# Gathering the last column of every chunk on GpSimd instead of by SyncE's row transfers

### What does this kernel compute?

```python
edge_index = jnp.stack([src, dst])          # edges sorted by dst
h = jnp.maximum(_layernorm(x, axis=-1), 0.0)
x = x + _L0_gnn_ref(h, edge_index, edge_type_8, ...)   # two RGAT convolutions
...
out_j = xw[etype, src]                       # the gather
attn = ex / (denom[dst] + 1e-16)             # ex: softmax numerators over dst
agg = segment_sum(attn[:, :, None] * out_j, dst)
...
h_prime = segment_sum(h[src] * attention[:, None], tgt)        # L1: GAT
node_repr = segment_sum(xw[etypes, src] * norm, dst)           # L2: RGCN
message = relu(node_feats[edge_index[1]] + edge_feats)         # L3: GINE
message_reduce = segment_sum(message, edge_index[0])
```

### What was edited?

GpSimd's loop goes over all 62 columns; SyncE's row transfers, the lists, their loads, stores and arithmetic, and the waits for them are taken out. SyncE's loop still stores the zeros into `h_edge`, once per chunk, after `idx_ready`.

```diff
@@ SyncE, start
-            for j in range(2):
-                of = slice(j * P, (j + 1) * P)
-                sp.dma_start(list_src[:, of],
-                             a["src"].rearrange("(p c j) -> c p j", p=P, c=CH)[:, :, J - 2 + j]).then_inc(loaded, 16)
-                sp.dma_start(list_type[:, of],
-                             a["edge_type_8"].rearrange("(p c j) -> c p j", p=P, c=CH)[:, :, J - 2 + j]).then_inc(loaded, 16)
-            indices = [sp.alloc_register(f"row{k}") for k in range(RUN)]
             sp.wait_ge(dst_ready, 1)
             sp.dma_start(dst_f.rearrange("(p s) k -> p (s k)", p=P), dst_v).then_inc(idx_dram, 16)
             sp.dma_start(sub_last, sub_v).then_inc(idx_dram, 16)
-            sp.wait_ge(lists_ready, 1)
-            sp.dma_start(row_lists[0:CH, :], row_list[:, :]).then_inc(lists_out, 16)
...
@@ SyncE, every chunk
-                        sp.dma_start(row_list[b:b + 1, mine[0]:mine[1]],
-                                     row_lists[bass.ds(i * 2 + (CH * ROW_KIND[l] + b), 1),
-                                               mine[0]:mine[1]]).then_inc(list_in[b], 16)
-                    for b in range(2):
-                        sp.wait_ge(idx_ready, i * 2 + ((CH + 2) * l + b + 1))
+                        sp.wait_ge(idx_ready, i * 2 + (b + ((CH + 2) * l + 1)))
                         sp.sem_inc(chunk_begun, 1)
-                        sp.wait_ge(list_in[b], i * 16 + 16 * (CH // 2 * l + 1))
-                        sp.sem_inc(chunk_begun, 1)
-                        for k0 in range(mine[0], mine[1], RUN):
-                            n = min(RUN, mine[1] - k0)
-                            sp.load(indices[0:n], row_list[b:b + 1, k0:k0 + n])
-                            for k, row in enumerate([sp.snap(r) for r in indices[0:n]]):
-                                sp.dma_start(row_place(l, b, k0 + k),
-                                             row_bytes(l, row)).then_inc(rows_in[b][row_group(k0 + k)], 16)
...
@@ GpSimd, every chunk
-                        for j in range(gathered_columns(l)):
+                        for j in range(J):
                             gather(G[:, b, 1 + j, :], tables[l], idx[:, b, j:j + 1], gathered[l][b])
@@ VectorE, start
-            dve.wait_ge(loaded, 16 * 9)
-            done(stt(out=list_type, in0=list_src, scalar=float(REL), in1=list_type, op0=ALU.mult, op1=ALU.add))
...
+            dve.wait_ge(loaded, 16 * 5)
@@ VectorE, every chunk
-                            dve.wait_ge(gathered[l][b], i * (16 * gathered_columns(l)) + 16 * gathered_columns(l))
-                            for part, (lo, hi) in enumerate(ROW_GROUPS):
-                                dve.wait_ge(rows_in[b][part], i * (16 * (hi - lo)) + 16 * (hi - lo))
+                            dve.wait_ge(gathered[l][b], i * (16 * J) + 16 * J)
```

More of the change, by code:

```diff
@@ L65 @@
 PF = D // PIECES
[L66 to L70, removed]
 QUARTERS = 4
@@ L147, in build @@
         src_ends = dram("src_ends", (2, NP))
-        row_lists = dram("row_lists", (3 * CH, ROWS), I32)
         X = sb("X", [P, NT, D])
@@ L171, in build @@
         edge0 = sb("edge0", [P, 1])
-        row_list = sb("row_list", [CH, ROWS], I32)
         iota_r = sb("iota_r", [P, REL])
@@ L335, in build @@
         low_in = [sem(f"low_in{k}") for k in range(2)]
[L336 to L339, removed]
         dst_ready = sem("dst_ready")
@@ L507, in piece @@
             return slice(q * PF, (q + 1) * PF)
[L509 to L524, removed]
         block = ctx.enter_context(nc.Block())
@@ L554, in _ @@
             sp.dma_start(sub_last, sub_v).then_inc(idx_dram, 16)
-            sp.wait_ge(lists_ready, 1)
-            sp.dma_start(row_lists[0:CH, :], row_list[:, :]).then_inc(lists_out, 16)
-            sp.dma_start(row_lists[CH:2 * CH, :], list_src).then_inc(lists_out, 16)
-            sp.dma_start(row_lists[2 * CH:3 * CH, :], list_type).then_inc(lists_out, 16)
             for l in LAYERS:
@@ L627, in _ @@
                     sp.wait_ge(stored[q], 16 * TURNS * (l + 1))
-                if l == CONV1:
-                    sp.wait_ge(lists_out, 48)
-                mine = (P, ROWS)
+                he = h_edge.rearrange("(p j) k -> p (j k)", p=P)
+                w = J * D // QUARTERS
                 with sp.Fori(0, CH // 2) as i:
                     for b in range(2):
-                        sp.dma_start(row_list[b:b + 1, mine[0]:mine[1]],
-                                     row_lists[bass.ds(i * 2 + (CH * ROW_KIND[l] + b), 1),
-                                               mine[0]:mine[1]]).then_inc(list_in[b], 16)
-                    for b in range(2):
-                        sp.wait_ge(idx_ready, i * 2 + ((CH + 2) * l + b + 1))
-                        sp.sem_inc(chunk_begun, 1)
-                        sp.wait_ge(list_in[b], i * 16 + 16 * (CH // 2 * l + 1))
-                        sp.sem_inc(chunk_begun, 1)
-                        for k0 in range(mine[0], mine[1], RUN):
-                            n = min(RUN, mine[1] - k0)
-                            sp.load(indices[0:n], row_list[b:b + 1, k0:k0 + n])
-                            for k, row in enumerate([sp.snap(r) for r in indices[0:n]]):
-                                sp.dma_start(row_place(l, b, k0 + k),
-                                             row_bytes(l, row)).then_inc(rows_in[b][row_group(k0 + k)], 16)
-                        he = h_edge.rearrange("(p j) k -> p (j k)", p=P)
-                        w = J * D // QUARTERS
+                        sp.wait_ge(idx_ready, i * 2 + (b + ((CH + 2) * l + 1)))
+                        sp.sem_inc(chunk_begun, 1)
                         sp.dma_start(he[:, bass.ds(i * (2 * J * D) + (b * J * D + l * w), w)], zeros_d[:, 0:w]).then_inc(big_zero, 16)
@@ L1757, in _ @@
                 nth = l
[L1758 to L1761, removed]
                 if l == RGCN:
```

### What did one profiled run look like?

One profiled execution on the slowest core, in us unless ns is written; L12 is line 12 of the kernel. 1 busy time (PEld: TensorE's weight loads), 2 busy tenths in 40 slices (PEclk: granted clock), 3 DMA queues, 4 the chain that ended last, 5 costly groups with the idle time before them and its releaser, 6 DMA issues.

```text
span 22671.2 us, 176459 instructions
## 1 busy us (share of the span) xinstructions
PE 5317.0 (23%) x30665; PEld 3878.0 (17%) x30665; DVE 10613.1 (47%) x9483; ACT 5424.3 (24%) x4707; POOL 16445.2 (73%) x17069
## 2 busy tenths in 40 slices
PE   2000000020000001222222266666662222222201
PEld 1000000010000001222222255555551000000001
DVE  2444444324444443565666568888884111111166
ACT  1222222222222221111111132222221111111175
POOL 6777777677777776777777667777776777777733
PEclk9999999999999999666666655555555666666655
DMA  6333333333333332222222232222222222222164
GB/s 198 80 77 82 77 82 76 80 96 77 82 77 82 76 77 48 61 64 60 61 63 61 60 92 59 62 59 59 62 59 69 78 76 76 77 83 76 66 237 160
DMA packets 818099, 1838.52 MB, mean 81 GB/s; under 512 B 396681, under 2 KB 431205, under 8 KB 762825
## 3 DMA queue, kind: packets, MB, share of 16 engines
q0 software_dynamic: 544128, 569.36, 13.8%
q10 hardware_dynamic: 88736, 721.35, 8.1%
q1 hardware_dynamic: 184489, 541.60, 7.0%
HBM read 1007.48 MB, written 929.23 MB: 85 GB/s over the span
## 4 chain that ended last, share of the span: by engine, by line
POOL 66%; issue 23%; PE 4%; DVE 3%; DMA 3%; ACT 1%; ACTq 0%; SPq 0%; POOLq 0%; DVEq 0%
POOL region L682 54%; POOL by_src L772 11%; DMA region<-by_src 2%; PE ps L1240 1%; DVE region L1575 1%; POOL q_rel L743 1%; PE ps L1201 1%; PE ps L1242 1%; PE ps L1203 1%; DVE region L1604 1%; POOL h_edge L755 0%; POOL q_one L743 0%; DMA by_src<-region,idx 0%; ACTq L828 0%; PE ps L1283 0%
## 5 line engine op out<-in xcount | busy, mean ns | idle before, releaser
L682 POOL DMA_INDIRECT region<-table,idx x12688 | 12002.3, 946 | 3940.3 <-issue 3879.7
L772 POOL DMA_INDIRECT by_src<-region,idx x3224 | 3131.7, 971 | 1008.9 <-issue 998.0
L1991 DVE TENSOR_TENSOR region<-ps,region 128x248 f32<-128x248 f32 (+1 forms) x156 | 74.4, 477 | 3916.0 <-DMA region<-table,idx 2500.6
L1249 PE MATMUL ps<-ident,region 128*68 128x128 f32 (+1 forms) x3 | 1.3, 444 | 7997.0 <-DVE region L2054 7997.0
L1808 DVE TENSOR_TENSOR region<-ps,region 128x2048 bf16<-128x2048 f32 x833 | 1845.7, 2216 | 14.9 <-DVE region L1802 8.2
L899 ACT COPY region<-region 128x4216 f32<-128x4216 f32 (+1 forms) x156 | 1182.3, 7579 | 2478.3 <-DVE region L2037 2478.3
L1145 PE MATMUL ps<-region 98*128 98x128 f32 x6448 | 1658.3, 438 | 323.6 <-DVEq L1874 192.9
L1570 DVE CAST region<-src 128x62 f32 (+1 forms) x52 | 11.6, 224 | 3473.5 <-DMA by_src<-region,idx 3473.4
L1240 PE MATMUL ps<-region,ident 128*128 128x512 f32 (+1 forms) x832 | 809.4, 1062 | 3151.9 <-DVE region L1575 3151.9
L1145 PEld LDWEIGHTS ps<-region 98*128 98x128 f32 x6448 | 1456.4, 330 | 411.3 <-DVEq L1874 270.1
L1946 DVE TENSOR_TENSOR_SCAN region<-region,ps 128x1008 f32<-128x1008 f32 x624 | 1382.9, 2244 | 10.7
(11 more groups left out here) (294 smaller groups left out, 16221.0 us busy)
## 6 DMA issues: line engine op xcount, KB each, us to landing
sums<-region ACTq DMA_DIRECT2D x104, 2232.0 KB
region<-table SPq DMA_DIRECT2D x13312, 0.3 KB
sums<-region ACTq DMA_DIRECT2D x104, 1984.0 KB, 11.1
region<-table,idx POOLq DMA_INDIRECT x12688
region<-table SPq DMA_DIRECT2D x6656, 0.3 KB
region<-table SPq DMA_DIRECT2D x6656, 0.2 KB
sums<-region ACTq DMA_DIRECT2D x52, 2046.0 KB
region<-by_src SPq DMA_DIRECT2D x52, 2015.0 KB, 9.6
```

The source lines that it names most:

```text
L682: pool.indirect_dma_start(out=to, out_offset=None, in_=table, in_offset=bass.IndirectOffsetOnAxis(ap=index, axis=0)).then_inc(s, 16)
L772: pool.indirect_dma_start(out=by_src, out_offset=bass.IndirectOffsetOnAxis(ap=idx[:, b, j:j + 1], axis=0), in_=MSG[:, b, j, :], in_offset= ...
```

### How long did it take before?

| what | value |
|---|---|
| time, median of 3 | 22,627.18 us (22,624.99 to 22,628.49) |
| the profiled execution | 22,672.98 us, span 22,671.2 us |
| GpSimd (POOL) busy | 16,445.2 us, 73% of the span |
| VectorE (DVE) busy | 10,613.1 us, 47% |
| ScalarE (ACT) busy | 5,424.3 us, 24% |
| TensorE (PE) busy | 5,317.0 us, 23% |
| share of the chain that ended last | POOL 66%, issue 23%, PE 4%, DVE 3%, DMA 3% |
| row transfers issued by SyncE | 26,624 of 0.2 to 0.3 KB |

### What was predicted before the run?

GpSimd's back-to-back gathers were taken to bound the four changed layers, at a pitch of about 1.252 us. Sum: 22,627 + 260 (added gathers) − 18 (earlier start) = 22,869 us, between 22,840 and 22,895.

### Did it help?

The edit cost 1.1% of the run time.

The changed kernel took 22,870.5 us (median of 6, 22,864.1 to 22,873.4) against 22,627.6 us (22,625.0 to 22,630.7) for the kernel before: ratio 1.0107, 95% interval 1.0094 to 1.012, which is 243 us slower. Executions of one kernel fell into groups some 40 us apart (the traced one of the changed kernel took 22,911.4 us, that of the kernel before 22,673.0), so only differences to the kernel before within a group are used: 243 us in the timed runs, 238.5 us between the two traced spans.

The account below looks back on a forecast made before the run.

Parts of the forecast that it names:

- 208 × 1.252 = 260 us: GpSimd's table gathers in the four layers: one more gather in each of 208 chunks, wholly on the path, adds 260 us.
- Freeing SyncE: SyncE's row transfers in the chunks: off GpSimd's path, as SyncE waits about 16 us a chunk; removing them frees a waiting engine.
- The start: SyncE's list loads before the first searches: without them the store and the table work behind it come about 18 us sooner.
- The way to a faster kernel: SyncE's 26,624 transfers slow GpSimd's gathers; without them pitch falls 21 ns or more, giving 270 us, 22,600 us; chance faster 0.02.

### Why was the prediction right?

The forecast was 22,869 us, between 22,840 and 22,895; the kernel took 22,870.5 us.

**The main cause: 208 more gathers on the engine that set the pace.** GpSimd sends one gather of 128 rows after another, 946 ns busy and 306 ns of issue, in both kernels, and waits for an index only 60 us in all four layers. Each gather added to it moves the end by its whole pitch: 208 × 1.252 = 260 us was the term. In the traces the 208 added 255.9 us to GpSimd's gathers. With 200 of them taken out again the changed kernel fell by 251.1 us, to 8 us under the kernel before, which is 1.256 us for one.

**Freeing SyncE was worth next to nothing in the chunks.** The forecast read this from SyncE's own waits: about 16 us in nearly every chunk, for VectorE's next indices. Its 128 row transfers of a chunk took 52.8 us in the trace of the kernel before, where GpSimd's 61 gathers took 76.4 us:

```profile
2307.13 52.82 SPq L645 DMA_DIRECT2D region<-table  x128
```

After the change SyncE waits 12,336 us longer, and the table's gathers have the same mean to the nanosecond. With SyncE's rows sent to a spare place while GpSimd gathered every column, the kernel stayed 263.5 us over the kernel before: the cost is having the column on GpSimd, whatever SyncE does.

**The start gave back 15 us, forecast as 18.** The loads of the row lists stood ahead of the store that is read by GpSimd's first gathers, those of the searches for each node's edges. The forecast let the store, and the table behind it, come 18 us sooner. Without the loads the store was issued at 25.93 us and no longer at 49.10, and the first gather of the searches started at 31.75 us and no longer at 55.20, 23 us sooner. Not all of it reached the layers: the first 98 gathers of the searches took 1,083 ns on average in place of 1,022, and the next 98 took 1,024 in place of 1,008, so the table's first gather came 15.2 us sooner. With the lists alone put back, unused, the kernel was 255 us over the kernel before instead of 243, and the table's first gather came at 452.2 us instead of 439.3. The other 2.3 us came back only with the row transfers as well, when it started at 454.5 us; what they are is not shown. The term was right in its mechanism and 3 us too large.

**The way to a faster kernel was real and too small.** For the change to gain, SyncE's 26,624 small transfers had to be slowing each of GpSimd's gathers; the forecast put this at 21 ns or more, for a time of 22,600 us. The forecast set this aside because the searches' gathers, with no such transfers beside them, take 1,008 to 1,022 ns. These means are raised by a few long gathers; the median is 947 ns, in the same trace the same as that of the table's gathers beside the transfers. The slowing measured 0.4 ns: 16,143.3 us of gathers beside transfers to the spare place and 16,138.1 us without them. From the kernel before to the changed one the pitch fell by 0.3 ns, some 4 us in all. Left out of the sum, these about make up for the 3 us by which the start was taken too large, so the sum came out closer than its terms, which is luck.

The Trainium skill, "DMA: Bandwidth & Descriptors", section "Issuing engines are not separate DMA queues", says that starting DMAs on several engines at once saves only the issuing sequencer's time, "which is usually small relative to the DMA itself". The first half fits these traces: apart from the start, what the change cost is GpSimd's time to send 208 more gathers. Whether that time is small beside the DMA itself no trace here shows, as none gives the landing of the table's gathers; but it is the time that counts in this kernel: 1.25 us for 128 rows of 0.2 to 0.3 KB, back to back, sets the pace of the four layers. The Trainium skill, "Perfetto Trace Analysis", section "DMA Optimizations", says that balancing DMAs across the engines that can start them may help where descriptor generation is the bottleneck. This case agrees: one column of 62 on SyncE was worth 243 us.

### What carries over to other kernels?

Where one engine sends small indirect DMAs back to back, with only issue between them, the price of one more is its pitch, busy time and issue gap together, times the count; here it held to 2%. SyncE waited in nearly every turn of the loop and gave next to nothing back when it was relieved, so the work moved from it to the pacing engine was a loss, however clumsy it had looked (128 transfers for one). Look at what the removed work did at the start as well: strided loads of lists stood ahead of a store that the first stage waited for.

### What did the runs show that was not expected?

GpSimd does not take the same time for a gather in every execution of one kernel. The changed kernel without its last column ran once in 22,622.1 us and nine times between 22,660.1 and 22,665.9, at the same granted clock of TensorE (0.749 or 0.750). The trace is of the short execution; GpSimd's groups in it:

```profile
L627 POOL DMA_INDIRECT region<-table,idx x12696 | 11981.2, 944 | 3937.1 <-issue 3876.8 <-DVE idx L1703 60.3
L717 POOL DMA_INDIRECT by_src<-region,idx x3224 | 3123.1, 969 | 1007.8 <-issue 1001.4 <-ACT region L968 6.4
```

Its gathers take 944 ns and its scatters 969 ns, where the other four traces, none of them of a short execution, show 946 and 971. In sums: 12,696 gathers at the 945.96 ns of the kernel before (12,002.3 / 12,688) in place of 943.70 are 28.7 us, and 3,131.7 us of scatters in place of 3,123.1 are 8.6 us, together 37 us of the 42 us to the nine others' median. Little else moved: the issue between the table's gathers is 305.4 ns (305.5 in the changed kernel), and GpSimd's 52 copies take 3,496 ns against 3,498. One of the four executions with SyncE's rows sent to a spare place stood apart too, 22,905.3 us against 22,934.3 to 22,938.2, but there is no trace of it. What changes GpSimd's rate from one execution to the next was not tried. It means that here 40 us can't be read off two single executions, and that a difference of a few us is better read from the gathers' rows.
